# Four buffers for k's transposed halves, and k's transpose issued ahead of the probabilities' in every step

**Profiler page.** The page is one execution under the profiler, slowest core; times in us unless marked ns, Lnnn a source line. Parts: engine busy times, 40 slices in busy tenths (PEclk is TensorE's granted clock), DMA queues, the critical chain, the costliest instruction groups (busy, mean ns, idle before and its releaser), DMA issues.

```text
span 467.2 us, 14674 instructions
## 1 busy us (share of the span) xinstructions
PE 406.7 (87%) x4462; PEld 314.6 (67%) x4462; DVE 424.5 (91%) x1245; ACT 423.0 (91%) x1460; POOL 386.6 (83%) x360
## 2 busy tenths in 40 slices
PE   0269868989999999999999999999989679788886
PEld 0247656758778777778778787787778455556555
DVE  3899998879999999999999999999989868999995
ACT  3599999969999999999999999999989579899972
POOL 2037676879999999999999999999989966888882
PEclk9976998989999999999999999999999999999998
DMA  8941933336535435445444344454454531000011
GB/s 292 430 177 25 303 73 78 68 71 156 113 90 119 107 90 125 99 106 118 90 112 112 90 113 112 92 118 105 100 129 92 114 69 24 11 25 34 22 36 57
DMA packets 140238, 50.18 MB, mean 107 GB/s; under 512 B 135856, under 2 KB 137904, under 8 KB 139312
## 3 DMA queue, kind: packets, MB, share of 16 engines
q1 hardware_dynamic: 139920, 48.78, 41.0%
q10 hardware_dynamic: 288, 1.05, 0.6%
HBM read 14.16 MB, written 2.10 MB: 35 GB/s over the span
## 4 chain that ended last, share of the span: by engine, by line
POOL 33%; issue 24%; DVE 20%; ACT 11%; PE 7%; DMA 3%; POOLq 1%; DVEq 1%; SPq 0%; ACTq 0%
POOL rkq L556 13%; POOL phl L568 7%; POOL work L546 6%; ACT work L724 5%; POOL qshl L533 4%; DVE ham L1241 3%; ACT work L748 2%; DMA stage<-in_wqP 2%; DVE work L1298 1%; DVE TM L1057 1%; POOL stage L610 1%; ACT qshl L746 1%; PE KQ L386 1%; POOL hrr L616 1%; DVE qhl L1075 1%
## 5 line engine op out<-in xcount | busy, mean ns | idle before, releaser
L724 ACT ACTIVATE work<-SO,nbias,rkq 128x128 f32<-128x128 f32 x256 | 110.5, 508 | 2.2 <-DVE kqe L1084 0.8
L556 POOL TENSOR_TENSOR rkq<-kqe,negh 128x8 f32<-128x8 f32 x65 | 106.7, 1641 | 6.0 <-DVE kqe L1084 5.9
L386 PE MATMUL KQ<-hT,wqs 128*128 (+1 forms) x1536 | 102.8, 225 | 2.0 <-DVE qhl L1075 2.0
L386 PEld LDWEIGHTS KQ<-hT,wqs 128*128 128x128 f16 x1536 | 95.2, 101 | 7.0 <-DVE qhl L1075 2.3
L533 POOL TENSOR_TENSOR qshl<-work,qshl 128x512 f16<-128x512 f32 x64 | 74.0, 1156 | 29.6 <-ACT work L748 29.6
L386 PE MATMUL EB<-As,ohl 128*128 128x256 f16 x768 | 95.0, 274 | 0.1
L386 PEld LDWEIGHTS EB<-As,ohl 128*128 128x128 f16 x768 | 75.4, 98 | 22.8 <-issue 0.6
L568 POOL TENSOR_TENSOR phl<-work,phl 128x512 f16<-128x512 f32 x64 | 74.1, 1158 | 8.4 <-DVE phl L1154 8.0
L546 POOL TENSOR_TENSOR work<-work,rinv 128x512 f32<-128x512 f32 x64 | 66.6, 1040 | 7.2 <-DVE rinv L1041 7.2
L386 PEld LDWEIGHTS SO<-kT,qhl 128*128 128x128 f16 x768 | 45.4, 99 | 27.9 <-DMA kT<-khl 17.9
L386 PE MATMUL SO<-kT,qhl 128*128 128x128 f16 x768 | 54.4, 221 | 9.9 <-DMA kT<-khl 5.8
(11 more groups left out here) (158 smaller groups left out, 913.6 us busy)
## 6 DMA issues: line engine op xcount, KB each, us to landing
xs<-in_xP SPq DMA_DIRECT2D x4, 512.0 KB, 21.1
stage<-in_wqP SPq DMA_DIRECT2D x4, 512.0 KB, 10.6
wvo<-in_woP SPq DMA_DIRECT2D x1, 2048.0 KB, 18.0
out<-wqs SPq DMA_DIRECT2D x16, 128.0 KB, 1.7
raw<-in_ctxT ACTq DMA_DIRECT2D x1, 1024.0 KB, 6.5
wvo<-in_wvP SPq DMA_DIRECT2D x1, 1024.0 KB, 13.7
raw<-in_ctxP SPq DMA_DIRECT2D x1, 1024.0 KB, 20.0
kT<-khl SPq DMA_TRANSPOSE x64, 2.8
```

The source lines that it names most:

```text
L386: last = matmul(out, lhsT=left(i), rhs=right(j), start=start and n == 0, stop=stop and n == 2)
L556: pool.tensor_tensor(rkq[:, g % 4, :], kqe[:, g % 2, :], negh[:, 0:2 * HG], ALU.pow).then_inc(root_ok, 1)
L724: ins = act.activation(pe[:, s, c], SB[:, c], ACT.Exp, scale=rkq[:, (g - AT_X + 1) % 4, HG + h:HG + h + 1], bias=nbias[:, s, h:h + 1], acc ...
```

**Timings so far.**

| what | value |
|---|---|
| time, median of 3 runs | 469.65 us (466.9 to 472.0) |
| the profiled execution | 468.96 us, span of its records 467.2 us |
| granted TensorE clock, mean | 0.97 |
| busy PE, DVE, ACT, POOL | 406.7, 424.5, 423.0, 386.6 us |
| chain that ended last | POOL 33%, issue 24%, DVE 20%, ACT 11%, PE 7%, DMA 3% |
| transposes of k, of the probabilities | 64 and 64, median 2.8 us from issue to landing |

**Computes.**

```python
def attention(hidden_states, encoder_hidden_states):      # 16 x 128 x 256, 16 x 128 x 128
    q = (hidden_states @ Wq).reshape(B, Sq, H, D)
    k = (encoder_hidden_states @ Wk).reshape(B, Skv, H, D)
    v = (encoder_hidden_states @ Wv).reshape(B, Skv, H, D)
    q, k = rmsnorm(q, gq), rmsnorm(k, gk)
    scores = jnp.einsum('bqhd,bkhd->bhqk', q, k) * scale
    attn = jax.nn.softmax(scores, axis=-1)
    out = jnp.einsum('bhqk,bkhd->bqhd', attn, v).reshape(B, Sq, H * D)
    return out @ Wo

def ffn(x):                                               # I = 1024
    h = silu(bit_linear(x, w_gate)) * bit_linear(x, w_up)
    return bit_linear(rms_norm(h, ln_weight), w_down)

x = x + attention(layernorm(x), ctx)
x = x + ffn(layernorm(x))
```

**Modification.** Buffers and the order of two issues.

`kT`, which holds the transposed halves of k, gets four slots instead of two. The issue of k's transpose therefore waits for the scores of four tiles earlier, and the scores read slot `r`, the tile modulo four. SP issues k's transpose before the probabilities' in every step; before, it did so only from the last step but one on. To make room, the attention output's halves (`ohl`) move into a part of `wvo` whose weights are no longer needed by then. The semaphores keep two counters for the landings, and `khl` keeps two slots.

```diff
-        kT = sb("kT", [P, 2, 2, GW], F16)
+        kT = sb("kT", [P, 4, 2, GW], F16)
...
-        ohl = sb("ohl", [P, 2, 2, GW], F16)
...
+        ohl = wvo[:, 2 * GW:4 * GW].bitcast(F16).rearrange("p (s a n) -> p s a n", s=2, a=2)
...
                     sp.wait_ge(klo_ok, k + 1)
-                    if k >= 2:
-                        sp.wait_ge(s_ps, k - 1)
-                    sp.dma_start_transpose(kT[:, k % 2, :, :].rearrange("p a (h n) -> p (a h) n", h=HG),
+                    if k >= 4:
+                        sp.wait_ge(s_ps, k - 3)
+                    sp.dma_start_transpose(kT[:, k % 4, :, :].rearrange("p a (h n) -> p (a h) n", h=HG),
                                            khl[:, k % 2, :, :].rearrange("p a n -> p (a n)")).then_inc(kT_in[k % 2], 16)
...
-                if t >= NT - 1:
-                    k_transpose(t)
+                k_transpose(t)
                 if t >= 4:
                     k = t - 4
                     sp.wait_ge(plo_ok, k + 1)
...
-                if t < NT - 1:
-                    k_transpose(t)
...
-                                    lambda j: kT[:, s, j, c], True, True)
+                                    lambda j: kT[:, r, j, c], True, True)
```

**Predicted.** The prediction took the engines to bound the loop; three PE waits outside its regular steps sum to 5.25 us, some comes back, leaving about 4: 469.65 - 4 = 465.6 us, range 461.5 to 470.0 in 8 cases of 10.

**Outcome.** The edit saved 1.5% of the run time.

The changed kernel takes 461.02 us (median of 4 runs, 459.76 to 462.16). Its ratio to the kernel before is 0.9847, with a 95% interval of 0.9801 to 0.9892: 7.2 us less, between 5.1 and 9.3. The median lies half a microsecond under the low end of the range that was forecast; 469.65 us times the ratio, 462.5 us, lies inside it.

A forecast was written before the change was run, and what follows sets the result against it.

The forecast's parts named there:

- the sign: Whole kernel: forecast faster, 465.6 us against 469.65; faster by over 1% 0.40, within 1% 0.53, slower by over 1% 0.07.
- Inside the loop the engines bound the kernel, and the change takes none of their work off.: In the loop: PE, ACT, POOL and DVE are busy 77.07 to 78.82 of 79.12 us, so the change cannot shorten it.
- The late landings: Outside the loop's regular steps: three PE waits for late transposes of k, 5.25 us in all, are covered by 3 us slack.
- The longest wait, 2.20 us: While the pipeline fills: PE's 2.2 us wait for the transposed k goes away.
- The wait of 1.52 us behind the loop: Behind the loop, at 347.78 us: PE's wait of 1.52 us for the transposed k goes away.
- The wait of 1.53 us near the end of the attention: Behind the loop, at 367.90 us: PE's wait of 1.53 us for the transposed k goes away.
- Such give-back: Some of the 5.25 us returns as waits for the exponentials or POOL's roots, leaving a gain of about 4 us.
- With four buffers the wait for the scores is gone, so the issue moves up by about 3.4 us.: In a loop step: without waiting for scores of two steps earlier, k's transpose issues about 3.4 us sooner than at 254.45.
- The way to a slower kernel: Outside the loop: k's transpose delays the probabilities' by 1.26 us in some eight steps, giving about 480 us.

**Why the sign was right and the size was not.**

**The main cause.** The kernel is faster because k's transpose is issued as soon as k's low half is written, and no more behind the probabilities' transpose, which needs POOL's last piece of the step. With the order alone changed, two slots kept, the kernel took 460.07 us, ratio 0.986 (0.9806 to 0.9914). With the four slots and the moved output halves but the old order it took 467.34 us, ratio 0.9976 (0.9951 to 1.0002). In the trace of the changed kernel no wait names the transposed k; before, PE lost 5.8 us to it in five waits, and its weight loads waited for it 35 times.

**Inside the loop the engines bound the kernel, and the change takes none of their work off.** This step of the forecast, which gave the loop no share of the gain, failed. The loop went from 19.78 to 19.56 us an iteration of four steps, some 2.2 us in 39 steps, with the same work. With the new order in the loop only, an iteration took 19.56 us and the kernel 2.7 us less (1.1 to 4.4); with the new order everywhere but in the loop, an iteration took 19.80 us. The forecast took PE, busy for 78.82 of 79.12 us, to be full. But the ends of matmuls in that column are modelled, and the records of PE overlap (in the last rows below, k's product is booked to 251.54 and the scores start at 251.38), so that short waits vanish in it. The starts show them. Before, a loop step of PE's timeline reads:

```profile
256.40 0.81 PE L386 MATMUL KQ<-wks,cTs 128*128 128x512 f16 x3
257.25 0.84 PE L386 MATMUL SO<-kT,qhl 128*128 128x128 f16 x12
```

and after:

```profile
250.73 0.81 PE L386 MATMUL KQ<-wks,cTs 128*128 128x512 f16 x3
251.38 0.83 PE L386 MATMUL SO<-kT,qhl 128*128 128x128 f16 x12
```

From the start of k's product to that of the scores it takes 0.65 us when nothing holds them, and took 0.85 us here. In four steps of the loop in a row (k's products at 182.31 to 197.06 us before, 177.32 to 192.06 after) this distance was 0.65, 0.71, 0.64 and 0.85 us before, and 0.64 to 0.65 after: 0.28 us more in an iteration, of which the pace shows 0.22. The list of waits before said so too, in a line that the forecast did not use (weight loads of the scores: us in total, times, longest):

```profile
PEld SO L386 <- DMA kT<-khl: 17.9, 35, 2.7
```

The Trainium skill says that the profiler estimates TensorE's end times instead of observing them (Perfetto Trace Analysis, Per-instruction lifecycle); these starts agree: 0.81 us are booked for a product whose successor may start 0.65 us after it.

**The late landings.** The forecast put the whole gain on three stops of PE for transposes of k that landed late, 5.25 us less some 1.25 us that come back. This mechanism was right as far as it went. The transposes did not get quicker: five took over 4 us from issue to landing before, and five after. But they start earlier: in a loop step a landing of median length now comes 3.2 us before the scores that read it start, and no late one stopped PE. Two of the three terms were there, one wasn't:

- The longest wait, 2.20 us, was priced at 2.2 us and put into the filling of the pipeline; it lies in the loop's first iteration. Between two issues of the probabilities' transpose it cost 3.20 us in the traced run: the granted clock fell behind it, to means of 0.71 and 0.86 in two stretches of 4 us, which mix the levels of 1.2 and 2.4 GHz. With the new order left out there, PE stopped in the same place for 1.91 us, the clock stayed at 1.00, and the stop cost 1.73 us. So in these two traces the term's size went with whether the clock fell behind the stop. The Trainium skill has it that activity releases the throttle and its lack brings it back (TensorE: Matmul & The Clock Gate, What's actually happening); the trace agrees in that the fall came behind PE's wait of 2.20 us, but none came behind the one of 1.91 us.
- The wait of 1.52 us behind the loop was worth 1.66 us, as forecast.
- The wait of 1.53 us near the end of the attention was worth nothing. At the same tile PE now waits 1.49 us for the exponentials. Such give-back was forecast in general, 1.25 us in all, and this is one place where it fell.

With the new order outside the loop only, the kernel took 4.6 us less (2.8 to 6.4), where the forecast had 4 us for these stops. That these come near each other is in part luck, as one term came out 1 us larger and another at nothing. The sum of 4 us thus missed mainly by the loop's 2 to 3 us.

**With four buffers the wait for the scores is gone, so the issue moves up by about 3.4 us.** The amount came about, the reason was wrong. With two slots and the new order the slot's wait stopped SP ahead of 5 issues of 64, all before the loop; the scores that it waits for had ended, in the loop step that the forecast read, 2.8 us before k's low half was written. It was the order that moved the issue up.

**The way to a slower kernel**, a probabilities' transpose held up by k's in front of it, did not come: with the order alone changed, the probabilities' median to landing stayed at 2.8 us, and one wait of a weight load, 1.5 us, goes with them, as one of that length did before.

What stays open: of the traced pair's 9.2 us, about 0.7 us at tiles 6 to 8, 0.4 us between tiles 57 and 58 and 0.35 us behind tile 60 are not put down to anything; of 0.6 us between tiles 50 and 55, a wait of PE of 0.32 us for the transposed k may account for a part. How a PE wait of 0.2 us comes round the loop through the other engines was not traced, nor why the clock fell behind one stop and not behind the other.

**What to carry to other kernels.**

Where one engine issues transfers one after the other, issue first what is ready first. A transfer that stands behind another's wait inherits that wait (here k was written at 251.05 us and issued at 254.45), and more buffers don't help if the buffer's wait isn't the one that ends last (ratio 0.9976 with the buffers alone, 0.986 with the order alone). The issuing engine's own list of waits tells which it is. Where a transfer lands just as it is needed, the loop isn't bound by its engines alone, even when each shows 97% busy or more: compare the starts of the instructions in the waiting step with those of a step that doesn't wait. Price a stop of PE with the clock that follows it, and slack by the latest landings, not the median.

**What the runs showed of the hardware that was not expected.**

Late landings go with instruction fetches. In the traces of the six kernels above, 34 of the 768 transposes took over 4 us to land, against a median of 2.8. During all 34 a packet of the instruction queue q8 was under way between issue and landing; of the 625 transposes that had no instruction packet in that time, none took so long. Such a packet alone doesn't make a landing late: 109 transposes had one and landed within 4 us, 39 of them with one on q8. And six of the 34, one in each trace at 51 to 54 us, also stood behind 3 MB of weight loads. Here the packets of one late landing in the kernel before, the one that PE waited 2.20 us for, from its issue at 92.61 us to 97.31:

```profile
q1 hardware_dynamic: 2025, 0.50, 48.2%
q8 instruction: 1, 0.02, 2.1%
...
kT<-khl SPq DMA_TRANSPOSE x1, 4.7
```

The packet took 2.1% of 16 engines' 4.7 us, which is 1.6 us of one engine, and the landing is 1.9 us over the median. The page of before counts 13 such packets with 0.21 MB, 16 KB each. Between 110 and 310 us, while the loop runs, there are none on q8 in any of the six traces, and no transpose took over 3.5 us; the late landings lie ahead of the loop, around its entry and its end, and behind it. The Trainium skill says that instruction memory is refilled in blocks of 16 KiB over a DMA queue of the sequencer's own (Runtime: NRT & Kernel Launch, Instruction fetch mechanics); the packets' size agrees. The Trainium skill calls the cost of crossing such a block mostly hidden (same section); here PE stopped for up to 2.2 us where such a packet went with a transpose without slack. The Trainium skill also says that an engine drains a whole packet before it turns to another queue (DMA: Bandwidth & Descriptors, Queues, rings and completion order), which would fit the 1.6 us. That the fetch is the cause is argued from this coincidence and not shown: no run moved the fetches.
